# Moving one more score block from TensorE selection to GpSimd gathers in the front stage of a two-layer graph kernel

### Which function is being tuned?

```python
z = jnp.einsum('ni,hoi->nho', h, Wfc)                 # 3750 x 8 x 64
s_src = jnp.einsum('nho,ho->nh', z, a_src)            # 3750 x 8
s_dst = jnp.einsum('nho,ho->nh', z, a_dst)
e = jax.nn.leaky_relu(s_src[src] + s_dst[dst], negative_slope=NEG_SLOPE)
m = jax.ops.segment_max(e, dst, num_segments=N)
ex = jnp.exp(e - m[dst])
alpha = ex / segment_sum(ex, dst, num_segments=N)[dst]
```

### Which lines change?

`PB = 9` blocks of each chunk are selected by TensorE instead of ten, still in five picks: four of 512 edges and a fifth of 256. GpSimd gathers six blocks instead of five, so 192 indirect DMAs in each layer instead of 160. The rows of node numbers that SyncE loads have 2304 columns instead of 2560. One more block is turned, at pick 77 in layer 0 and 74 in layer 1. Some scratch tiles move, and the last gathered block waits for the score table.

```diff
-TBLK = 5
+PB = 9
+TBLK = -(-PB // 2)
-GS = GC - 2 * TBLK
+GS = GC - PB
...
-TURNS_AT = ({**{22 + 3 * n: ("d", n) for n in range(GC - 1)}, 72: ("d", GC - 1), **{m: ("g", i) for i, m in enumerate((4, 9, 14, 38, 54))}},
-            {**{4 + 4 * n: ("d", n) for n in range(GC - 1)}, 78: ("d", GC - 1), **{m: ("g", i) for i, m in enumerate((2, 7, 21, 37, 53))}})
+TURNS_AT = ({**{22 + 3 * n: ("d", n) for n in range(GC - 1)}, 79: ("d", GC - 1), **{m: ("g", i) for i, m in enumerate((4, 9, 14, 38, 54, 77))}},
+            {**{4 + 4 * n: ("d", n) for n in range(GC - 1)}, 78: ("d", GC - 1), **{m: ("g", i) for i, m in enumerate((2, 7, 21, 37, 53, 74))}})
...
-        S = TBLK * SB
+        S = PB * GE
...
-        G0 = 2 * TBLK
+        G0 = PB
+        wide_of = lambda b: min(SB, S - b * SB)
+        part_cols = lambda b: slice(b * SB, b * SB + wide_of(b))
...
                 for i in range(PICKS_BEFORE[layer], GS):
+                    if i == GS - 1:
+                        pool.wait_ge(table_ready, 1)
                     pick(i)
...
-                            ins = v.tensor_scalar(onehot[:, m % OH, half, :], row_slots[c % 2][:, 0, b * SB:(b + 1) * SB], k.lanes[:, half:half + 1], None, ALU.is_equal)
+                            ins = v.tensor_scalar(onehot[:, m % OH, half, 0:wide_of(b)], row_slots[c % 2][:, 0, part_cols(b)], k.lanes[:, half:half + 1], None, ALU.is_equal)
...
+                        w_ = wide_of(m % TBLK)
                         for part in range(3):
                             for half in range(2):
-                                mm = nc.tensor.matmul(k.ps[5 + m % 2][0:HT * H, :], parts[:, part, half, :], onehot[:, m % OH, half, :],
+                                mm = nc.tensor.matmul(k.ps[5 + m % 2][0:HT * H, 0:w_], parts[:, part, half, :], onehot[:, m % OH, half, 0:w_],
...
-                        nc.tensor.matmul(sums[b], k.spread[0:HT * H, at:at + P], masked[0:HT * H, (m - 1) % 2, :],
+                        nc.tensor.matmul(sums[b][:, 0:wide_of(b)], k.spread[0:HT * H, at:at + P], masked[0:HT * H, (m - 1) % 2, 0:wide_of(b)],
```

More of the change, by code:

```diff
@@ L74 @@
 NEVER = 9999.0
-assert TBLK * 2 + GS == GC and all(len(a) == GC + GS for a in TURNS_AT) and HT * H <= P and HT * 2 == NT
+assert PB + GS == GC and all(len(a) == GC + GS for a in TURNS_AT) and HT * H <= P and HT * 2 == NT
 assert NT % TB == 0 and MT % TB == 0 and NT % CB == 0 and STEPS % RING == 0 and RING % MS == 0 and RING % COEF == 0 and RING % OS == 0 and OS <= MS < HEAD and J == 2 and PQ * Q0 == CAP and NG >= NGR and P * CH * GC * J == EPAD
@@ L230, in front @@
         table = sb("table", [P, 3, NT, H], BF16)
[L231 to L235, removed]
+        rest = d[:, CL - GE:CL - GE + NT * H].rearrange("p (t h) -> p t h", h=H)
+        room = d[:, KC * D:S]
+        by_kind = room[:, 0:P].rearrange("p (c h) -> p c h", h=H)
+        incl = room[:, 0:NT]
+        et = room[:, P:P + H]
+        spare = room[:, P + H:]
         wa = spare[:, 0:KC * 2 * H].rearrange("p (c n) -> p c n", c=KC)
-        incl, std = (spare[:, KC * 2 * H + n * NT:KC * 2 * H + (n + 1) * NT] for n in range(2))
-        picked = d[:, TBLK * SB:]
-        g_d = edge[:, 2, S:].rearrange("p (r j n) -> p r j n", r=DR, j=J)
+        std = spare[:, KC * 2 * H:KC * 2 * H + NT]
+        picked = d[:, S:]
+        g_d = edge[:, 2, S:S + DR * J * P].rearrange("p (r j n) -> p r j n", r=DR, j=J)
         cc = sb("cc", [P, 2, 2, CH], F32)
@@ L270, in front @@
         group_tiles = lambda g: range(g * SG, min(NT, (g + 1) * SG))
-        s_t = d[0:2 * H, TBLK * SB:TBLK * SB + 2 * SG * P].rearrange("s (u n) -> s u n", u=2)
+        s_t = d[0:2 * H, S:S + 2 * SG * P].rearrange("s (u n) -> s u n", u=2)
         s_taken, s_turned = sem("s_taken"), sem("s_turned")
-        G0 = 2 * TBLK
+        G0 = PB
+        wide_of = lambda b: min(SB, S - b * SB)
+        part_cols = lambda b: slice(b * SB, b * SB + wide_of(b))
         block_cols = lambda g: slice(g * GE, (g + 1) * GE)
@@ L549, in _ @@
                         dve.wait_ge(selected, m)
-                        v.scalar_tensor_tensor(masked[0:HT * H, u, :], row_slots[c % 2][0:HT * H, 1, b * SB:(b + 1) * SB], k.half_tile[0:HT * H, 0:1],
-                                               k.ps[5 + u][0:HT * H, :], ALU.is_equal, ALU.mult).then_inc(mask_done, 1)
+                        v.scalar_tensor_tensor(masked[0:HT * H, u, 0:wide_of(b)], row_slots[c % 2][0:HT * H, 1, part_cols(b)], k.half_tile[0:HT * H, 0:1],
+                                               k.ps[5 + u][0:HT * H, 0:wide_of(b)], ALU.is_equal, ALU.mult).then_inc(mask_done, 1)
                 if layer == 0:
@@ L732, in _ @@
                     act.wait_ge(block_done, (CH - 1) * TBLK + b + 1)
-                    nc.scalar.copy(e[:, b * SB:(b + 1) * SB], sums[b])
+                    nc.scalar.copy(e[:, part_cols(b)], sums[b][:, 0:wide_of(b)])
         PIECES = 5
```

### What does the profiler show before the change?

One profiled execution on the slowest core, in us unless ns is written; L12 is line 12 of the kernel. 1 busy time (PEld: TensorE's weight loads), 2 busy tenths in 40 slices (PEclk: granted clock), 3 DMA queues, 4 the chain that ended last, 5 costly groups with the idle time before them and its releaser, 6 DMA issues. The chain is left out here.

```text
span 4752.2 us, 59856 instructions
## 1 busy us (share of the span) xinstructions
PE 3160.2 (67%) x12336; PEld 2066.8 (43%) x12337; DVE 2371.5 (50%) x4106; ACT 933.0 (20%) x2418; POOL 1554.2 (33%) x1595
## 2 busy tenths in 40 slices
PE   5292846776677786179996724964777677744991
PEld 2041424555555454164442311533555555543670
DVE  5071874555555586651112200465555555596444
ACT  2010002222222363001111200001222222241120
POOL 1616005444454100003331473004454454300225
PEclk9596978888888886559998866987888888856995
DMA  4021525444444211015565301614444444314336
GB/s 133 10 85 26 115 73 150 138 139 128 140 141 140 70 72 61 0 56 152 156 158 136 62 14 28 163 64 115 134 141 136 133 143 138 108 55 149 127 120 210
DMA packets 330683, 513.61 MB, mean 108 GB/s; under 512 B 172484, under 2 KB 177860, under 8 KB 329744
## 3 DMA queue, kind: packets, MB, share of 16 engines
q0 software_dynamic: 113824, 311.79, 24.0%
q1 hardware_dynamic: 92720, 194.54, 11.9%
q10 hardware_dynamic: 123840, 3.94, 1.5%
HBM read 423.20 MB, written 86.92 MB: 107 GB/s over the span
## 5 line engine op out<-in xcount | busy, mean ns | idle before, releaser
L893 POOL DMA_INDIRECT aggregate_zg<-z_rows,src_groups x940 | 888.2, 945 | 1467.5 <-SPq L901 664.2
L961 PE MATMUL bank<-aggregate_msg,aggregate_onehot 128*128 128x260 f32 x2816 | 833.9, 449 | 153.5 <-DVE aggregate_msg L927 114.9
L961 PEld LDWEIGHTS bank<-aggregate_msg,aggregate_onehot 128*128 128x128 f32 x2816 | 590.2, 221 | 265.6 <-issue 171.0
L927 DVE TENSOR_TENSOR aggregate_msg<-aggregate_zg,bank 128x1024 f32<-128x1024 f32 x528 | 639.2, 1211 | 10.4 <-issue 8.9
L859 ACT COPY acc<-bank x530 | 313.8, 592 | 1251.1 <-PE bank L947 615.6
L922 DVE TENSOR_SCALAR aggregate_onehot<-bank,step_base,dst_groups 128x128 f32<-128x128 f32 x704 | 256.6, 405 | 560.8 <-remote 299.0
L367 POOL DMA_INDIRECT front_d<-src_scores,src_chunks x320 | 303.8, 949 | 187.9 <-issue 97.2
L947 PE MATMUL bank<-zero_bf 128*128 128x2 bf16 x1060 | 120.3, 171 | 323.8 <-ACT acc L859 308.0
L621 PE MATMUL bank<-front_w,front_edge 128*128 128x512 f32 x360 | 198.0, 688 | 194.1 <-issue 163.0
L947 PEld LDWEIGHTS bank<-zero_bf 128*128 128x128 bf16 x1060 | 111.5, 105 | 456.7 <-issue 392.5
L1615 POOL DMA_INDIRECT exp_xg<-hn_rows,exp_gather_tok x64 | 66.4, 1038 | 673.2 <-DVE exp_gather_tok L1639 509.6
(11 more groups left out here) (374 smaller groups left out, 4312.7 us busy)
## 6 DMA issues: line engine op xcount, KB each, us to landing
exp_w<-in_L_ffn_w SPq DMA_DIRECT2D x32, 1024.0 KB
slot_out<-exp_y SPq DMA_DIRECT2D x66, 256.0 KB, 2.0
z_rows<-front_z SPq DMA_DIRECT2D x60, 256.0 KB
hn_rows<-fin_xn SPq DMA_DIRECT2D x20, 768.0 KB, 3.5
aggregate_zg<-z_rows,src_groups POOLq DMA_INDIRECT x940
front_early<-src_key SPq DMA_DIRECT2D x16, 640.0 KB
front_early<-src_tile SPq DMA_DIRECT2D x16, 640.0 KB
front_edge<-src_key SPq DMA_DIRECT2D x16, 640.0 KB
```

What stands on the lines that cost most here:

```text
L893: pool.indirect_dma_start(zg[:, r, j, :], None, k.z_rows[:, :], bass.IndirectOffsetOnAxis(k.src_groups[:, n:n + 1], 0)).then_inc(gathered[ ...
L927: v.tensor_tensor(msg[:, m, :, 0:HD].rearrange("p u (h d) -> p u h d", d=DH), z, bcast_last(scale[r % COEF].rearrange("p (u h) -> p u h", ...
L961: nc.tensor.matmul(k.banks[:, bank(t, half), 0:HW].rearrange("p a n -> p (a n)"), lanes_of(r % OS, j), msg[:, m, j * 2 + half, :], start=F ...
```

### How long did it take before?

| | us |
|---|---|
| Time, median of 3 runs (4733.47 to 4748.5) | 4747.98 |
| The profiled execution's own time | 4753.92 |
| Its span in the trace | 4752.2 |
| PE busy | 3160.2 (67%) |
| DVE busy | 2371.5 (50%) |
| POOL busy | 1554.2 (33%) |
| ACT busy | 933.0 (20%) |
| Layer 0: scatters and gathers that follow the first three blocks | 332 to 452 |
| Layer 0: last copy of the picks' sums into `e` begins | 635.06 |
| Layer 1: scatters and gathers | 2670 to 2911 |
| Layer 1: last copy of the picks' sums into `e` begins | 3168.78 |

### What was expected?

It took TensorE to bound the picks once gathers stop, and to stand nearly still while GpSimd gathers. Terms of 34 + 36 - 26 gave +44 us, lowered to +38: 4786 us, between 4762 and 4806 us.

### Did it help?

New time over old: 1.0119, so slower.

| | before | after |
|---|---|---|
| Time, median of 8 runs each, us | 4747.85 | 4799.72 |
| Lowest and highest, us | 4728.11 to 4755.96 | 4798.26 to 4809.33 |
| Profiled execution, own time and span, us | 4753.92, 4752.2 | 4794.74, 4793.0 |

The ratio on record is 1.0119, with a 95% interval of 1.0103 to 1.0135, so the change made the kernel about 1.2% slower. The two medians differ by 52 us, which is 1.1%.

What follows compares the result with a forecast made beforehand.

Steps and rivals of the forecast that it cites:

- a gather is time in which TensorE makes almost no headway: Layers 0 and 1, beside GpSimd's gathers: a z tile takes 22.4 us in layer 1 against 3.43 us without gathers.
- The stretch by 32 gathers, less what gets done in it: Starved picks (layer 0) and z (layer 1): 40 us more each, less work done, leaving 36 and 34 us.
- headway in the longer gathers: Gather stretches of both layers: a little taken off the summed +44 us, giving the forecast +38 us.
- The half of the fifth pick that falls away: Fifth picks: 0.8 to 1.07 us saved each, 16 in layer 1, about 14 in layer 0, some 26 us together.
- The sum: Whole kernel: 34 + 36 - 26 = +44 us, forecast as +38 us; slower by over 0.3% had chance 0.88.
- the starved stretch ends at its own time: Rival, gather stretches: scatters and their landing set the end, gathers hidden, 4722 us; faster by over 0.3% had chance 0.06.
- the DMA engines' bandwidth isn't what is short: Starved stretches beside gathers: DMA engines 8 to 9% busy, so bandwidth isn't short; cause not named.

### Why was the prediction right, and which term was off?

The kernel became slower because each layer has 32 more gathers, and TensorE nearly stands still while GpSimd issues gathers without a pause. With the sixth block's gathers left out and all else as changed, the kernel took 0.9949 of the time before; with them 1.0119. The difference is 80 us for 64 gathers, give or take 13; by the two traces the stretches with gathers grew by 75 us. So a gather costs about as much as GpSimd takes to issue it, 1.25 us. With at most four in flight, the same changed kernel took 0.9524 of the time before.

- That a gather is time in which TensorE makes almost no headway: right. In the changed kernel a tile of z takes 22.4 us beside gathers and 3.43 us without. That it is the gathers, and not a busy GpSimd, was shown by memsets in the place of the sixth block's gathers: they kept GpSimd for 37 us in layer 0 and 54 us in layer 1, and the kernel took 2.4 us more than without them.
- The stretch by 32 gathers, less what gets done in it: predicted at 36 us in layer 0 and 34 us in layer 1, measured at 39.2 and 36.0 in the two traces. Some 5 us too low together. The prediction then took 6 us more off its sum for headway in the longer gathers; that headway was already in these two terms, and no more of it came.
- The half of the fifth pick that falls away: predicted at 26 us for both layers. This is the term that was most mis-sized. The traces show 20.7 us, 11.7 in layer 0 and 9.0 in layer 1, and the kernel that has this part alone was 22 us below the one before. The prediction's 26 us for 30 fifth picks is 0.87 us each. The traces have 0.90 us in layer 0, where 13 of them follow the gathers, but only 0.56 us for each of the 16 in layer 1. In layer 1 the picks also started slower, 11.9 us from the last copy of z to the first turned block against 8.9 us before. The granted clock shows where most of that went: it was 0.50 in the changed kernel from 3038 to 3044, TensorE's level of 1.2 GHz, and the first 12 selecting matmuls took 5.35 us; in the kernel before it was 1.00 from 2986.4 to 2990, the level of 2.4 GHz, and they took 2.77 us. TensorE had stood idle for 3.71 us just before them in both kernels. Why the clock was lower there isn't shown.
- The sum: +44 us by the terms, +38 us as forecast, +52 us measured between the medians. Both terms were off to the side of too small a loss, so neither error hid the other. The terms as the traces have them give 39.2 + 36.0 - 20.7 = +54.5 us.
- That the starved stretch ends at its own time, so that more gathers are hidden and only the shorter picks count: refuted. The stretch grew with the gathers in both layers.
- That the DMA engines' bandwidth isn't what is short: right. They are 8 to 9% busy in the starved stretches. The Trainium skill, page "DMA: Bandwidth & Descriptors", section "Issuing engines are not separate DMA queues", says that DMAs of all issuing engines interleave on the same 16 engines. That alone would not account for the standstill: with at most four gathers in flight, the same engines carry 58 to 86 GB/s beside the gathers, against 10 to 14 in the changed kernel.

What holds TensorE in detail was left open by the prediction, and the runs narrow it down. Beside gathers it gets through one instruction each 1.40 us on the average, weight loads counted: 16 instructions of a z tile make 22.4 us, 20 make 28.0, and with half of z's matmuls left out 8 make 11.2 and 12 make 16.8. In z these instructions aren't spread out. The timeline of the changed kernel shows the matmuls of the twelfth z tile, and the copy of this tile out of its bank:

```profile
2782.11 5.49 PE L627 MATMUL bank<-front_w,front_edge 128*128 128x512 f32 x6 [16.37 <-issue]
2787.40 1.49 PE L627 MATMUL bank<-front_w,alpha 128*128 128x512 f32 x2
...
2831.93 0.59 ACT L722 COPY front_z<-bank 128x512 f32<-128x512 f32 x1 [21.81 <-remote]
```

The eight matmuls run in one burst that ends at 2788.9, and ScalarE copies their result only 43 us later. The copy waits for these matmuls and for the store of the tile two before it, whose bytes had moved by 2784. TensorE in turn may not begin a tile before the copy of the tile two before is done, so it stands idle. What is late in z is thus the signal from one engine to the next, not the arithmetic. In layer 0 there is also a row of small matmuls that wait for nothing, here from 145.13 to 149.33, among the gathers of the changed kernel, and there TensorE itself goes step by step:

```profile
145.13 0.10 PEld L607 LDWEIGHTS bank<-front_e 128*128 128x128 bf16 x1 [2.69 <-issue]
145.33 0.94 POOL L371 DMA_INDIRECT front_d<-src_scores,src_chunks  x1 [0.30 <-issue]
146.53 0.18 PE L607 MATMUL bank<-front_e 128*128 128x30 bf16 x1 [2.62 <-issue]
146.58 0.94 POOL L371 DMA_INDIRECT front_d<-src_scores,src_chunks  x1 [0.30 <-issue]
147.83 0.95 POOL L371 DMA_INDIRECT front_d<-src_scores,src_chunks  x1 [0.30 <-issue]
147.93 0.10 PEld L607 LDWEIGHTS bank<-front_e 128*128 128x128 bf16 x1 [2.70 <-issue]
149.08 0.94 POOL L371 DMA_INDIRECT front_d<-src_scores,src_chunks  x1 [0.30 <-issue]
149.33 0.18 PE L607 MATMUL bank<-front_e 128*128 128x30 bf16 x1 [2.62 <-issue]
```

A matmul of 0.18 us starts 1.40 us after its weight load, and the next load 1.40 us after that. What it is inside the chip that passes one instruction, or the word of its end, per 1.40 us stays open. Every run here was recorded in the same way, so the runs can't say either whether the recording has a part in it.

### What carries over to other kernels?

Before work is moved to an engine that is idle, look at how the others fare in the stretches where that engine already does such work: the page showed GpSimd a third busy, yet each further gather cost about its full 1.25 us, because TensorE stood beside it. Measure a stretch's progress, tiles or picks per us, with and without the neighbour, and price the move by that. Where long rows of indirect DMAs run beside other work, issue a few and wait for them to land: here a wait after every fourth gather took the changed kernel from 1.0119 to 0.9524 of the time before, much of it beside gathers that the kernel before has too. Look then at who waits for the gathered data, as each block comes later.

### What did the runs show of the hardware?

- Indirect DMAs issued by GpSimd at 1.25 us each slowed TensorE to one instruction, matmul or weight load, per 1.40 us on the average, with matmuls of 30 columns as with those of 512, and with the DMA engines 8 to 9% busy. In z the twelfth tile was copied 43 us after its last matmul. The granted clock was 0.54 to 0.62 in those stretches, and 0.95 in z after them.
- The slow pace outlasts the gathers. In the changed kernel the last one began at 2970.20 and took 1.09 us, a copy of a z tile came at 2977.61, and the next only at 2995.12:

```profile
2977.61 0.59 ACT L722 COPY front_z<-bank 128x512 f32<-128x512 f32 x1 [21.84 <-remote]
2995.12 0.59 ACT L722 COPY front_z<-bank 128x512 f32<-128x512 f32 x1 [16.92 <-remote]
```

The DMA view from 2974 to 2995, in 40 slices, shows one store moving at once and then nothing:

```profile
DMA  0000000003900000000000000000000000000000
GB/s 0 0 0 0 0 0 0 0 0 144 355 0 0 0 0 0 0 0 0 0 0 0 0 0 0 0 0 0 0 0 0 0 0 0 0 0 0 0 0 0
```

- With four gathers in flight at most the slowing was gone beside them, though not in the wake of 30 scatters issued without a pause. GpSimd needed 6.2 to 7.1 us for four gathers beside z of layer 1, and up to 11.2 us beside its picks, instead of 5.0.
- The end of an indirect DMA in GpSimd's timeline isn't its landing: after the fourth of a batch, GpSimd waited at least 1.5 us more for the landing, 2.4 us in the mean and up to 6.35 us. The Trainium skill, page "Perfetto Trace Analysis", section "DMA Instruction — SWDGE (GPSIMD)", says that the profiler's end for such a DMA is the end of descriptor generation, not of the data's movement. The trace agrees, as these waits show.
